# A vision tower of four layers on eight cores: one Block for a whole stage, and expert products inside the gates

## Chip, cores, metric

One Trainium2 chip, all 8 cores. Each core works on its own 4 of the 32 images with the same program; nothing passes between the cores. The metric is the device time of one launch in microseconds, that of the slowest core, as the median of several runs.

## What is computed

An image gives 37 tokens of 256 values. Four layers follow, each an attention-like part and an expert part, both added to the stream `h` (`_L0_tok_ref` makes the tokens):

```python
h = h + _L0_attn_ref(_layernorm(h), ...)   # gated running sums
h = h + _L0_ffn_ref(_layernorm(h), ...)    # 8 linear experts, the best 2 summed
h = h + _L1_attn_ref(_layernorm(h), ...)   # latent attention, 8 heads
h = h + _L1_ffn_ref(_layernorm(h), ...)    # 8 linear experts (+2 null), 2 weighted
h = h + _L2_attn_ref(_layernorm(h), ...)   # state space
h = h + _L2_ffn_ref(_layernorm(h), ...)    # 16-head attention, then 8 MLP experts
h = h + _L3_attn_ref(_layernorm(h), ...)   # gated running sums
h = h + _L3_ffn_ref(_layernorm(h), ...)    # soft mixture of 8 MLP experts
```

The expert parts that matter here: a gate chooses two experts for each token,

```python
logits = flat @ router_weight.T + router_bias
_, topk_idx = jax.lax.top_k(jax.nn.softmax(logits, axis=-1), 2)
y = jnp.einsum('th,ehk->tek', flat, weight) + bias[None]
out = jnp.take_along_axis(y, topk_idx[:, :, None], axis=1).sum(axis=1)
```

and in layer 2 each expert is `gelu(xt @ W1 + b1) @ W2 + b2` with 1024 inner values, weighted by the gate. All is in fp32.

## The kernel before

**Shapes.** A core holds 4 sequences of 37 tokens, 148 in all (COLS), as two tiles of 74 rows. The stream is `m.h`, the normed activations turned with the channels on partitions are `m.xT` (two halves of 128 channels by 148 tokens). A matmul in fp32 shows as two records in the trace.

**Blocks.** Each part is a function with a Block of its own (`m.block()`, L138): `tokens`, `decayed_sums`, `gate`, `small_experts`, `latent_attention`, `gate`, `small_experts`, `state_space`, `small_head_attention`, `gate`, `experts_mlp`, `gated_sums`, `gated_output`, `slot_weights`, `soft_experts`, `store`, sixteen Blocks. In a Block each engine has its own program, and semaphores order them; at its end all engines meet before the next Block starts. Five times (after the experts of layers 0 and 1, after `state_space`, after `experts_mlp`, after `gated_output`) `m.end_stage()` (L91) also clears the semaphores used so far and lets all engines meet again. The five that precede a norm show in the trace under L93, the plain ends under the line of the function that follows or ends.

**A norm** (`Normalise`, L270): VectorE takes the statistics (L286, L289, L291), GpSimd the power -1/2 (L330), VectorE subtracts and scales (L307), TensorE transposes (L342), ScalarE and VectorE copy the two halves to `m.xT` (L357, L324). TensorE's program begins with `m.keep_warm(11)` (L132), 11 matmuls on a tile of zeros whose result nobody reads.

**The gate** (L554): TensorE makes the logits (L586), then `m.keep_warm(14)`, then waits for the weights and transposes them (L592). VectorE does softmax and top 2 in small linked steps (L617 to L637), ScalarE the exponential (L599) and the copy of the turned weights to `wtsT` (L601).

**The linear experts** (`small_experts`, L680): TensorE spreads each expert's weights over 128 partitions with a matmul of 8 rows (L700), adds the biases (L703), then for each of the 8 experts VectorE multiplies `m.xT` with the spread weight (L728, three buffers) and TensorE adds the product with the expert's matrix in one PSUM bank (L711, 4 matmuls each). ScalarE copies the sum (L657), TensorE turns it back (L663), VectorE adds it to `h` (L673).

**The MLP of layer 2** (`experts_mlp`, L1399): the spread (L1434) and biases (L1437); ScalarE copies all shares to SBUF (L1474). For each expert TensorE raises in 8 pieces (L1459, 16 matmuls), ScalarE applies gelu (L1481), VectorE multiplies with the share (L1498), TensorE lowers the expert before (L1445). GpSimd squares the slot embeddings for layer 3 beside it from the Block's start (`SlotRows.pool`, L1527), VectorE sums the squares after expert 1 (L1534).

**Layer 3's experts**: `slot_weights` ends with the transposes of `csum` (L1912) and their copy; `soft_experts` begins with two bias products (L2049) and the raise of expert 0 in four pairs (L2061), whose results ScalarE and VectorE split in parts (L2151, L2183).

**`state_space`**: GpSimd scales the output matrix `wo` with the norm's weights (L1306) right after its own part of the norm.

Expert matrices come through a ring of four SBUF buffers (`m.load_item`, L119), 2 MB an item, loaded by the SP queue well before they are read.

## Time and profile before

| | us |
|---|---|
| median of 3 runs | 527.25 |
| the three runs | 526.63, 527.25, 554.13 |
| the profiled execution | 527.56 |
| span of its slowest core (core 0) | 525.8 |
| span of its fastest core (core 1) | 517.6 |

The profile is that of core 0 in one execution. Its time lies 1.8 us above the span: that is what comes before the first and after the last instruction. Engines: PE is TensorE's matmul, PEld its weight load, DVE VectorE, ACT ScalarE, POOL GpSimd, SP SyncE, which issues DMAs. PEclk is the clock that TensorE was granted, 1.00 for 2.4 GHz and 0.50 for 1.2 GHz. In a row of the timeline the bracket tells how long the engine had stood idle and what ended it; "PEq" followed by a line is a sequencer's event, here the end of a Block.

### The profile page before, as it was taken

How to read it: one execution, taken by the hardware profiler on the slowest of the kernel's cores; microseconds unless marked ns; L12 is line 12 of the kernel's file. 1: busy time of each engine (PE TensorE's matmuls, PEld its weight loads, DVE VectorE, ACT ScalarE, POOL GpSimd, SP SyncE). 2: the span in 40 equal slices, each digit the busy share in tenths (PEclk: the TensorE clock that was granted, in tenths of full speed). 3: DMA queues.
4: the chain of work that ended last, by engine and by line, in shares of the span. 5: the costliest groups of instructions: out<-in, count | busy, mean ns of one | idle time of the engine just before them, and what ended most of it. 6: DMA issues, size and time to landing. Idle time of an engine off the chain costs nothing. (4 is left out here: it accounts for less than half of the span.)

```text
span 525.8 us, 8775 instructions; the slowest of 8 cores (517.6 to 525.8 us)
## 1 busy us (share of the span) xinstructions
PE 472.8 (90%) x3396; PEld 421.9 (80%) x3396; DVE 207.0 (39%) x521; ACT 193.5 (37%) x428; POOL 46.4 (9%) x48
## 2 busy tenths in 40 slices
PE   7897979997997889999987967978999999999995
PEld 6656957797565789999976856567999999999995
DVE  1573242334634542632311964454433333243321
ACT  3311012002732415343506420358564555555440
POOL 0170000001003003100000440120000000000000
PEclk8999895788759997999998887989999999999999
DMA  8990088006300000388782000000004224130000
GB/s 214 306 299 4 1 261 303 1 0 205 140 0 2 1 1 2 107 268 265 237 286 120 1 0 0 1 0 2 2 1 161 63 99 161 25 136 2 1 1 12
DMA packets 7233, 48.55 MB, mean 92 GB/s; under 512 B 852, under 2 KB 1384, under 8 KB 1800
## 3 DMA queue, kind: packets, MB, share of 16 engines
q1 hardware_dynamic: 6996, 47.75, 27.6%
q8 instruction: 27, 0.44, 0.3%
q10 hardware_dynamic: 196, 0.24, 0.2%
q14 instruction: 14, 0.11, 0.1%
HBM read 47.83 MB, written 0.15 MB: 91 GB/s over the span
## 5 line engine op out<-in xcount | busy, mean ns | idle before, releaser
L132 PE MATMUL ps<-warm 128*128 128x128 f32 x390 | 59.5, 316 | 14.2 <-PEq L93 8.9
L132 PEld LDWEIGHTS ps<-warm 128*128 128x128 f32 x390 | 55.6, 227 | 18.2 <-issue 16.9
L2160 ACT ACTIVATE l3f_hid<-ps,l3f_mean_scale 128x512 f32<-128x512 f32 x64 | 44.3, 692 | 53.5 <-PE ps L2085 53.5
L2095 PE MATMUL ps<-l3f_combT,l3f_hid 128*128 128x37 f32 x512 | 61.4, 278 | 0.0
L2095 PEld LDWEIGHTS ps<-l3f_combT,l3f_hid 128*128 128x128 f32 x512 | 59.8, 192 | 0.0
L2183 DVE SCALAR_TENSOR_TENSOR l3f_upT<-ps,pack_l3f,l3f_upT 128x148 fp32r<-128x148 f32 x64 | 20.8, 368 | 65.3 <-ACT l3f_upT L2151 65.3
L2061 PE MATMUL ps<-xT,ring 128*128 128x148 f32 x256 | 38.9, 296 | 0.8 <-DVE l3f_upT L2183 0.8
L2105 PE MATMUL ps<-l3f_backT,ring 128*128 128x148 f32 x256 | 38.5, 295 | 0.7 <-DVE l3f_backT L2192 0.7
L2073 PEld LDWEIGHTS ps<-l3f_ident,l3f_upT 128*111 128x111 f32 x256 | 35.0, 177 | 5.1 <-DVE l3f_upT L2183 1.5
L2151 ACT ACTIVATE l3f_upT<-ps,pack_l3f 128x296 fp32r<-128x296 f32 x64 | 29.2, 512 | 18.3 <-PE ps L2061 18.1
L1498 DVE TENSOR_TENSOR l2m_hid<-l2m_act_out,l2m_share 128x148 f32<-128x148 f32 x64 | 20.0, 313 | 39.9 <-ACT l2m_act_out L1481 39.6
L1459 PE MATMUL ps<-xT,ring 128*128 128x148 f32 x256 | 35.5, 300 | 0.0
L1459 PEld LDWEIGHTS ps<-xT,ring 128*128 128x128 f32 x256 | 34.6, 200 | 0.3 <-issue 0.3
L2061 PEld LDWEIGHTS ps<-xT,ring 128*128 128x128 f32 x256 | 33.7, 190 | 1.2 <-DVE l3f_upT L2183 1.0
L2105 PEld LDWEIGHTS ps<-l3f_backT,ring 128*128 128x128 f32 x256 | 33.9, 190 | 0.8 <-issue 0.7
L2073 PE MATMUL ps<-l3f_ident,l3f_upT 128*111 128x128 f32 x256 | 33.2, 252 | 1.3 <-DVE l3f_upT L2183 1.3
L1445 PE MATMUL ps<-l2m_hid,ring 128*128 128x148 f32 x256 | 33.4, 289 | 0.0
L1445 PEld LDWEIGHTS ps<-l2m_hid,ring 128*128 128x128 f32 x256 | 32.7, 190 | 0.0
L2085 PE MATMUL ps<-l3f_up,l3f_to_slots 111*128 111x512 f32 x64 | 31.2, 488 | 0.0
L1481 ACT ACTIVATE l2m_act_out<-ps,pack_l2f 128x148 f32<-128x148 f32 x64 | 24.5, 383 | 15.6 <-PE ps L1459 9.5
L2137 DVE CAST l3f_up<-ps 111x512 fp32r<-111x512 f32 x32 | 22.0, 687 | 18.2 <-PE ps L2073 18.1
L2192 DVE COPY l3f_backT<-ps 128x296 f32<-128x296 f32 x32 | 15.0, 467 | 23.3 <-PE ps L2095 23.3
(432 smaller groups left out, 670.6 us busy)
## 6 DMA issues: line engine op xcount, KB each, us to landing
ring<-in_experts_dram SPq DMA_DIRECT2D x36, 1024.0 KB, 8.6
pack_l2a<-in_pack_l2a_dram SPq DMA_DIRECT2D x1, 1684.0 KB, 23.3
pack_l<-in_pack_l_dram SPq DMA_DIRECT2D x1, 1662.0 KB, 17.1
pack_l3a<-in_pack_l3a_dram SPq DMA_DIRECT2D x1, 1299.0 KB, 11.1
pack_l2f<-in_pack_l2f_dram SPq DMA_DIRECT2D x1, 1072.0 KB, 21.6
pack_l3f<-in_pack_l3f_dram SPq DMA_DIRECT2D x1, 1058.0 KB, 13.2
pack_l0a<-in_pack_l0a_dram SPq DMA_DIRECT2D x1, 1025.0 KB, 12.3
tok_w<-in_tok_w_dram SPq DMA_DIRECT2D x2, 384.0 KB, 7.3
```

The costliest lines, as they stand in the source:

```text
L132: self.nc.tensor.matmul(self.ps[:, bank, :128], self.warm[:, :], self.warm[:, :], start=True, stop=True)
L1445: mm = nc.tensor.matmul(back.sums[:, d, :], w2(e)[:, f, d * 128:(d + 1) * 128], hid[:, e % 2, f, :], start=False, stop=(e == E - 1 and f = ...
L1459: mm = nc.tensor.matmul(m.ps[:, up_bank(c), :COLS], w1(e)[:, k, f * 128:(f + 1) * 128], m.xT[:, k, :], start=(k == 0), stop=(k == KD - 1))
L1481: nc.scalar.activation(act_out[:, c % 4, :], m.ps[:, up_bank(c), :COLS], ACT.Gelu_apprx_tanh, bias=b1[:, e, f:f + 1]).then_inc(S["gelued"], 1)
L2061: mm = nc.tensor.matmul(raised_token(e, f), w1(e)[:, k, f * 128:(f + 1) * 128], m.xT[:, k, :], start=(k == 0), stop=(k == KD - 1))
L2073: mm = nc.tensor.matmul(m.ps[:STACK, 2 + half, q * 128:(q + 1) * 128], upT[:, e % 2, half * KH + q, s, :, :].rearrange("p c t -> p (c t)") ...
L2085: nc.tensor.matmul(m.ps[:, half, :], to_slots[:STACK, e, s, :], up[:, n % 2, half * HALF:(half + 1) * HALF], start=True, stop=True).then_i ...
L2095: mm = nc.tensor.matmul(m.ps[:, 6, f * T:(f + 1) * T], hid[:, n % 2, f * 128:(f + 1) * 128], combT[:, e, s * T:(s + 1) * T], start=True, s ...
L2105: mm = nc.tensor.matmul(back.sums[:, d, :], w2(e)[:, f, d * 128:(d + 1) * 128], backT[:, e % 2, f, :], start=False, stop=(e == E - 1 and f ...
L2137: copy(up[:, n % 2, half * HALF:(half + 1) * HALF], m.ps[:STACK, 2 + half, :]).then_inc(up_kept[half], 1)
L2151: nc.scalar.activation(upT[:, e % 2, f, :, 0:PARTS:2, :], src, ACT.Identity, bias=b1[:, e, f:f + 1]).then_inc(S["high"], 1)
L2160: nc.scalar.activation(hid[:, n % 2, half * HALF:(half + 1) * HALF], m.ps[:, half, :], ACT.Gelu, scale=mean_scale[:, e, s:s + 1]).then_inc ...
```

## The change

- One Block now spans a whole stage. `m.stages()` opens it, `m.block()` hands it out again and `m.scope()` keeps the tiles of a function until the stage ends. Six stages: layer 0 with the tokens; layer 1; `state_space`; layer 2's attention and experts; `layer3_attention`; layer 3's experts with the store. `end_stage()` is called twice, after layer 1 and after layer 2.
- Where a Block's end ordered two parts, a wait on a semaphore does it: `m.stream_ready` names the semaphore of the last addition to the stream, and the next norm's VectorE program, SP in `decayed_sums` and the engines of `store` wait for it; `m.weights_ready` the same for `wtsT`; `m.slots_ready` for the results of `slot_weights`.
- In the gates of layers 0 and 1 the warm-up of 14 gives way to the plain products of experts 0 to 2 (12 matmuls), kept in three banks; ScalarE copies them to SBUF. Later VectorE scales them with the spread weights, sums them, and adds the sum to that of the other five experts in one step that replaces ScalarE's copy. The row of products is five experts long.
- In the gate of layer 2 it gives way to the raise of expert 0 (16 matmuls, three pieces to a bank), and ScalarE applies gelu straight into `hid`. The shares are multiplied on in two steps of four pieces. The row begins with expert 1, behind the copy of the shares.
- VectorE instead of ScalarE copies the turned weights.
- GpSimd scales `wo` beside the experts of layer 1 instead of in `state_space`, and squares the slots after the first weighing of the MLP instead of at its start.
- `soft_experts` raises expert 0 ahead of its bias products, and `csum` is turned in bank 6 instead of 4.
- Patches, embedding matrix and position rows of `tokens` lie in the last two ring buffers.

```diff
+    def stages(self):
+        self.stream_ready = None
+        with ExitStack() as self.tiles:
+            with self.nc.Block(no_gpsimd_drain=True) as self.shared:
+                yield
+    @contextmanager
     def block(self):
-        return self.nc.Block(no_gpsimd_drain=True)
+        yield self.shared
+    @contextmanager
...
+        if self.source_ready is not None:
+            dve.wait_ge(*self.source_ready)
...
-                m.keep_warm(14)
+                early.tensor_early(pe)
...
-                act.wait_ge(turned, 1)
-                nc.scalar.activation(wtsT[:, :], m.ps[:8, 1, :COLS], ACT.Copy).then_inc(kept, 1)
+                early.scalar_early(act)
...
+                def keep_turned():
+                    dve.wait_ge(turned, 1)
+                    m.weights_ready = (kept, 1)
+                    nc.vector.tensor_copy(wtsT[:, :], m.ps[:8, 1, :COLS]).then_inc(kept, 1)
...
+def scale_state_space_output(nc, m, pool, after, count):
+    wo, norm_w = m.w["l2a_wo"], m.w["l2a_norm_w"]
+    m.wait_loaded(pool, "l2a")
+    pool.wait_ge(after, count)
+    nc.gpsimd.tensor_tensor(wo, wo, over(norm_w, D), ALU.mult).then_inc(m.sem("l2a_wo_scaled"), 1)
...
+    def tensor_early(self, pe):
+        m = self.m
+        for half in range(2):
+            m.wait_item(pe, self.item, half)
+        for e in range(self.EARLY):
+            for d in range(KD):
+                for k in range(KD):
+                    mm = self.nc.tensor.matmul(self.early_product(e)[:, d, :], self.ew[:, k, e, d * 128:(d + 1) * 128], m.xT[:, k, :],
+                                               start=(k == 0), stop=(k == KD - 1))
+            mm.then_inc(self.early, 1)
...
+    def scalar_early(self, act):
+        for e in range(self.EARLY):
+            act.wait_ge(self.early, e + 1)
+            self.nc.scalar.activation(self.shared[:, e, :, :], self.early_product(e), ACT.Copy).then_inc(self.early_kept, 1)
...
+        late = range(self.EARLY, E)
+        spread_order = (2, 3, 4, 5, 6, 7, 0, 1)
...
+                def scale_early(e):
+                    wait_spread(dve, e)
+                    dve.wait_ge(self.early_kept, e + 1)
+                    nc.vector.tensor_tensor(shared[:, e, :, :], shared[:, e, :, :], each(m.wide(0, E)[:, e, :], KD),
+                                            ALU.mult).then_inc(self.scaled, 1)
+                def sum_early(e):
+                    dve.wait_ge(self.scaled, e + 1)
+                    if e >= 2:
+                        dve.wait_ge(self.summed, e - 1)
+                    nc.vector.tensor_tensor(shared[:, 0, :, :], shared[:, 0, :, :], shared[:, e, :, :],
+                                            ALU.add).then_inc(self.summed, 1)
+                weigh(0)
+                weigh(1)
+                weigh(2)
+                scale_early(0)
+                weigh(3)
+                scale_early(1)
+                weigh(4)
+                scale_early(2)
+                sum_early(1)
+                sum_early(2)
+                dve.wait_ge(self.summed, self.EARLY - 1)
+                dve.wait_ge(self.multiplied, len(late))
+                nc.vector.tensor_tensor(back.kept[:, :, :], back.sums, shared[:, 0, :, :], ALU.add).then_inc(back.copied, 1)
                 back.vector_add(dve)
...
+    def raised_in(self, c):
+        if c < KF:
+            return self.m.ps[:, self.EARLY_BANK + c // 3, c % 3 * COLS:(c % 3 + 1) * COLS]
+        return self.m.ps[:, (4 + c) % self.UP_BANKS, :COLS]
+    def tensor_raise(self, pe, e, f):
+        c = e * KF + f
+        for k in range(KD):
+            mm = self.nc.tensor.matmul(self.raised_in(c), self.w1(e)[:, k, f * 128:(f + 1) * 128], self.m.xT[:, k, :],
+                                       start=(k == 0), stop=(k == KD - 1))
+        mm.then_inc(self.S["raised"], 1)
+    def tensor_early(self, pe):
+        self.m.wait_item(pe, self.FIRST, 0)
+        for f in range(KF):
+            self.tensor_raise(pe, 0, f)
+    def scalar_early(self, act):
+        b1 = self.m.w["l2m_b1"]
+        self.m.wait_loaded(act, "l2f")
+        for f in range(KF):
+            act.wait_ge(self.S["raised"], min(f // 3 * 3 + 3, KF))
+            self.nc.scalar.activation(self.hid[:, 0, f, :], self.raised_in(f), ACT.Gelu_apprx_tanh,
+                                      bias=b1[:, 0, f:f + 1]).then_inc(self.S["gelued"], 1)
+    def run(self):
+        nc, m, wtsT, beside, share, act_out, hid, back, S, FIRST = (
+            self.nc, self.m, self.wtsT, self.beside, self.share, self.act_out, self.hid, self.back, self.S, self.FIRST)
...
+                pe.wait_ge(S["share_kept"], 1)
+                for e in range(1, E):
...
+                dve.wait_ge(S["gelued"], KF)
+                for half in range(2):
+                    own = hid[:, 0, half * KF // 2:(half + 1) * KF // 2, :]
+                    nc.vector.tensor_tensor(own, own, each(share[:, 0, :], KF // 2), ALU.mult).then_inc(S["weighed"], KF // 2)
...
+    def pool(self, pool, after, count):
         m, slots = self.m, self.m.w["l3f_slots"]
+        pool.wait_ge(after, count)
...
+                pe.wait_ge(combT_kept, TILES)
                 for pair in range(KH):
                     raise_pair(0, pair)
+                m.wait_loaded(pe, "rows16")
+                pe.wait_ge(combT_kept, 2 * TILES)
+                pe.wait_ge(csumT_kept, 1)
+                for d in range(KD):
+                    nc.tensor.matmul(back.sums[:, d, :], b2[:, d * 128:(d + 1) * 128], csumT[:, :], start=(d == 0),
+                                     stop=False, skip_group_check=True)
                 pe.wait_ge(ident_rounded, 1)
+                for kept in to_slots_kept:
+                    pe.wait_ge(kept, E // 2)
                 turn(0)
...
+                        with m.stages():
+                            tokens(nc, m, dram, matrices)
+                            ups.signals()
+                            decayed_sums(nc, m, dram, ups, matrices)
+                            selecting_experts(nc, m, "l0f", 0, 8, False)
+                    with m.stages():
+                        latent_attention(nc, m, ups)
+                        selecting_experts(nc, m, "l1f", 1, 10, True)
                     m.end_stage()
-                    latent_attention(nc, m, ups)
-                    selecting_experts(nc, m, "l1f", 1, 10, True)
-                    m.end_stage()
-                state_space(nc, m, dram)
+                with m.stages():
+                    state_space(nc, m, dram)
+                with m.stages():
+                    layer2_ffn(nc, m, slotsT)
                 m.end_stage()
-                layer2_ffn(nc, m, slotsT)
-                m.end_stage()
-            layer3_attention(nc, m, dram)
-            m.end_stage()
-        layer3_ffn(nc, m, slotsT)
-        store(nc, m, out)
+            with m.stages():
+                layer3_attention(nc, m, dram)
+        with m.stages():
+            layer3_ffn(nc, m, slotsT)
+            store(nc, m, out)
```

## Rows read from the trace of the kernel before

**Rows 1.** The page: section 1, and one group of section 5
```profile
PE 472.8 (90%) x3396; PEld 421.9 (80%) x3396; DVE 207.0 (39%) x521; ACT 193.5 (37%) x428; POOL 46.4 (9%) x48
...
L1481 ACT ACTIVATE l2m_act_out<-ps,pack_l2f 128x148 f32<-128x148 f32 x64 | 24.5, 383 | 15.6 <-PE ps L1459 9.5
```

**Rows 2.** The cores: span and mean granted clock
```profile
core 0: 525.8 us, clock 0.920
core 1: 517.6 us, clock 0.939
```

**Rows 3.** Line L286, first statistics of a norm: idle before it (us, times)
```profile
  PEq L93: 5.6, 5
  PEq L990: 0.4, 1
```

**Rows 4.** Timeline, layer 0: start, length, engine, operation [idle before <-releaser]
```profile
48.30 3.37 PE L132 MATMUL ps<-warm 128*128 128x128 f32 x28
48.56 0.17 DVE L617 TENSOR_TENSOR l0fg_ex<-ps,pack_rows 74x16 f32<-74x16 f32 x1 [0.85 <-PE ps L586]
48.77 0.17 DVE L618 TENSOR_REDUCE l0fg_mx<-l0fg_ex 74x2 f32<-74x16 f32 x1
...
50.23 0.17 DVE L630 TENSOR_SCALAR l0f_wts<-l0fg_rest 74x16 f32<-74x16 f32 x1
...
51.51 0.29 PE L592 MATMUL ps<-ident,l0f_wts 74*8 74x74 f32 x2
...
52.49 2.25 PE L700 MATMUL ps<-l0f_wtsT,pack_rows 8*128 8x148 f32 x16 [0.69 <-PEq L579]
...
61.24 0.46 DVE L728 TENSOR_TENSOR l0fe_xw<-xT,ps 128x296 f32<-128x296 f32 x1 [0.55 <-PE ps L711]
62.25 0.46 DVE L728 TENSOR_TENSOR l0fe_xw<-xT,ps 128x296 f32<-128x296 f32 x1 [0.54 <-PE ps L711]
```

**Rows 5.** Stretches: us, busy of five engines (count), PEclk, DMA share, GB/s
```profile
199.80:206.60 6.80, 6.80 (x29) 6.51 (x29) 0.94 (x3) 3.59 (x5) 2.71 (x1) 0.51 0.01 2
216.50:269.00 52.50, 52.50 (x422) 52.50 (x421) 17.12 (x56) 20.67 (x52) 1.06 (x1) 1.00 0.79 243
...
361.50:515.00 153.50, 153.50 (x1273) 149.82 (x1272) 53.06 (x119) 81.27 (x152) 0.00 (x0) 1.00 0.15 56
```

**Rows 6.** Timeline, layer 2 MLP
```profile
198.36 0.69 DVE L1490 TENSOR_TENSOR h<-h,xn 74x512 f32<-74x512 f32 x1 [1.29 <-PEq L579]
198.36 3.03 PE L1434 MATMUL ps<-l2m_wtsT,pack_rows 8*128 8x148 f32 x16 [0.69 <-PEq L579]
198.38 4.13 POOL L1527 TENSOR_TENSOR l3s_scratch<-pack_l3f 128x2048 f32<-128x2048 f32 x1
...
201.80 1.16 ACT L1474 ACTIVATE l2m_share<-ps 128x1184 f32<-128x1184 f32 x1 [3.80 <-PE ps L1434]
...
216.53 4.19 PE L1459 MATMUL ps<-xT,ring 128*128 128x148 f32 x32
...
220.56 4.19 PE L1445 MATMUL ps<-l2m_hid,ring 128*128 128x148 f32 x32
```

**Rows 7.** Timeline, slot_weights into soft_experts
```profile
352.13 0.29 PE L1912 MATMUL ps<-ident,l3c_csum 74*8 74x74 f32 x2 [0.42 <-DVE l3c_csum L1971]
...
354.00 2.28 PE L2061 MATMUL ps<-xT,ring 128*128 128x148 f32 x16
```

**Rows 8.** Timeline, norms of layer 1 and of state_space
```profile
70.22 0.73 DVE L307 TENSOR_SCALAR xn<-h,l1a_ln_mv,l1a_ln_rstd 74x256 f32<-74x256 f32 x2 [0.81 <-POOL l1a_ln_rstd L330]
...
126.01 1.89 POOL L1306 TENSOR_TENSOR pack_l2a<-pack_l2a 128x1024 f32<-128x1024 f32 x1
126.07 2.30 DVE L307 TENSOR_SCALAR xn<-h,l2a_ln_mv,l2a_ln_rstd 74x256 f32<-74x256 f32 x2 [0.81 <-POOL l2a_ln_rstd L330]
```

**Rows 9.** Timeline, the end
```profile
521.41 0.87 DVE L676 SCALAR_TENSOR_TENSOR h<-ps,l3f_out_scale,h 74x256 f32<-74x256 f32 x2 [5.59 <-PE ps L663]
522.63 1.15 SPq L2227 DMA_DIRECT2D out_dram<-h  x2
```

More of the change, by code:

```diff
@@ L1 @@
-from contextlib import ExitStack
+from contextlib import ExitStack, contextmanager
 from math import prod
@@ L199, in tokens @@
     K = 6
-    with ExitStack() as ctx:
-        patches = m.sbuf(ctx, "tok_patches", [128, K, COLS])
-        w = m.sbuf(ctx, "tok_w", [128, K, D])
-        rows = m.sbuf(ctx, "tok_rows", [PAD_ROWS, 2, D])
+    with m.scope() as ctx:
+        last = m.ring[RING - 1][:, :]
+        patches = last[:, :K * COLS].rearrange("p (k n) -> p k n", k=K)
+        w = last[:, K * COLS:K * (COLS + D)].rearrange("p (k d) -> p k d", k=K)
+        rows = m.ring[RING - 2][:PAD_ROWS, :2 * D].rearrange("p (i d) -> p i d", i=2)
         base, pos = rows[:ROWS, 0, :], rows[:ROWS, 1, :]
@@ L415, in _ @@
             def _(sp):
+                sp.wait_ge(*norm.source_ready)
                 m.load_item(sp, 0)
@@ new lines, with __init__, early_product @@
+class SmallExperts:
+    EARLY_BANKS = (6, 7, 5)
+    EARLY = len(EARLY_BANKS)
+    def __init__(self, nc, m, ctx, name, group, item, wtsT):
+        self.nc, self.m, self.group, self.item, self.wtsT = nc, m, group, item, wtsT
+        self.xw = m.sbuf(ctx, name + "_xw", [128, 3, KD, COLS])
+        self.shared = m.sbuf(ctx, name + "_shared", [128, self.EARLY, KD, COLS])
+        self.back = TurnBack(nc, m, ctx, name, 4, 5)
+        self.early, self.early_kept, self.spread_out, self.weighed, self.multiplied, self.scaled, self.summed = (m.sem(f"{name}_{n}") for n in (
+            "early", "early_kept", "spread_out", "weighed", "multiplied", "scaled", "summed"))
+        self.ew = m.ring[item % RING][:, :].rearrange("p (k e n) -> p k e n", k=KD, e=E)
+    def early_product(self, e):
+        return self.m.ps[:, self.EARLY_BANKS[e], :KD * COLS].rearrange("p (d n) -> p d n", d=KD)
+    def tensor_early(self, pe):
[13 more added lines that the diff above has]
+    def run(self):
+        nc, m, group, item, wtsT, xw, back, shared, ew = (self.nc, self.m, self.group, self.item, self.wtsT, self.xw, self.back,
+                                                          self.shared, self.ew)
@@ L704, in _ @@
                                      stop=False, skip_group_check=True)
-                for half in range(2):
-                    m.wait_item(pe, item, half)
-                for e in range(E):
-                    pe.wait_ge(weighed, e + 1)
+                for n, e in enumerate(late):
+                    pe.wait_ge(self.weighed, n + 1)
                     for k in range(KD):
@@ L715, in _, with weigh @@
                 back.tensor_turn(pe)
-            @block.scalar
-            def _(act):
-                act.wait_ge(multiplied, E)
-                back.scalar_copy(act)
             @block.vector
             def _(dve):
-                for e in range(E):
-                    dve.wait_ge(spread_out, e - e % 2 + 2)
-                    if e >= 3:
-                        dve.wait_ge(multiplied, e - 2)
-                    nc.vector.tensor_tensor(xw[:, e % 3, :, :], m.xT[:, :, :], each(m.wide(0, E)[:, e, :], KD),
-                                            ALU.mult).then_inc(weighed, 1)
+                def weigh(n):
+                    e = late[n]
+                    wait_spread(dve, e)
+                    if n >= 3:
+                        dve.wait_ge(self.multiplied, n - 2)
+                    nc.vector.tensor_tensor(xw[:, n % 3, :, :], m.xT[:, :, :], each(m.wide(0, E)[:, e, :], KD),
+                                            ALU.mult).then_inc(self.weighed, 1)
@@ L730, in _ @@
                 back.vector_add(dve)
+            if group == "l1f":
+                @block.gpsimd
+                def _(pool):
+                    scale_state_space_output(nc, m, pool, self.weighed, 2)
 def selecting_experts(nc, m, name, item, n_exp, weighted):
-    with ExitStack() as ctx:
+    with m.scope() as ctx:
         wts = m.sbuf(ctx, name + "_wts", [ROWS, TILES, 8])
         wtsT = m.sbuf(ctx, name + "_wtsT", [8, COLS])
-        gate(nc, m, name + "g", name, n_exp, wts, wtsT, weighted)
-        small_experts(nc, m, name + "e", name, item, wts, wtsT)
+        experts = SmallExperts(nc, m, ctx, name + "e", name, item, wtsT)
+        gate(nc, m, name + "g", name, n_exp, wts, wtsT, weighted, experts)
+        experts.run()
@@ L1505, in _ @@
             def _(pool):
-                beside.pool(pool)
+                beside.pool(pool, S["weighed"], 1)
 class SlotRows:
@@ L1567, in layer2_ffn @@
     small_head_attention(nc, m, m.dram)
-    with ExitStack() as ctx:
+    with m.scope() as ctx:
         wts = m.sbuf(ctx, "l2m_wts", [ROWS, TILES, 8])
         wtsT = m.sbuf(ctx, "l2m_wtsT", [8, COLS])
-        gate(nc, m, "l2g", "l2f", 8, wts, wtsT, True, src=m.xn, affine=m.w["l2f_ln2"])
-        experts_mlp(nc, m, wts, wtsT, SlotRows(nc, m, ctx, slotsT))
+        experts = ExpertsMlp(nc, m, ctx, wtsT, SlotRows(nc, m, ctx, slotsT))
+        gate(nc, m, "l2g", "l2f", 8, wts, wtsT, True, experts, src=m.xn, affine=m.w["l2f_ln2"])
+        experts.run()
 def gated_sums(nc, m, dram, gT):
@@ L2046, in _ @@
             def _(pe):
-                m.wait_loaded(pe, "rows16")
-                for d in range(KD):
-                    nc.tensor.matmul(back.sums[:, d, :], b2[:, d * 128:(d + 1) * 128], csumT[:, :], start=(d == 0),
-                                     stop=False, skip_group_check=True)
                 def raise_pair(e, pair):
```

136 lines of the change are left out of this document (67 added, 69 removed).

## The prediction

> **What bounds the kernel now.** I read the page first, then the cores, the stretches, and the timeline around each seam between two stages. The slowest core spans 525.8 us [rows 2] and TensorE is busy for 90% of it, VectorE for 39%, ScalarE for 37% [rows 1]. Two long stretches are bound by TensorE alone: the layer 2 MLP (216.5 to 269 us, busy all 52.5 us) and the last MLP (361.5 to 515 us, busy all 153.5 us), both at the full clock, 2.4 GHz [rows 5]. What is taken from TensorE's work there is gained in full. Elsewhere a chain through VectorE sets the pace: the last addition into the stream, a Block's end, the statistics of the next norm. Before the ten norms VectorE stood idle behind a Block's end; the five ends that also clear semaphores took 5.6 us together, each of the five plain ones 0.4 us (0.39 in the rows of the timeline) [rows 3]. The cores do the same work but differ: core 0 needs 525.8 us at a mean clock of 0.920, core 1 517.6 us at 0.939 [rows 2]. A mean of 0.920 is 0.16 of 525.8 us, 84 us, at 1.2 GHz, and 0.939 is 63 us: 21 us more at half clock costs 8.2 us, 0.39 us each. They lie outside the two long stretches; 199.8 to 206.6 us, with the first work of the layer 2 MLP in it, ran at 0.51 on average [rows 5].
>
> **The change, part by part.** I work on the profiled execution (527.56 us, 1.8 us of it outside the span); it stands 0.3 us above the median of the runs shown, 527.25.
>
> *Seams.* Ten of fifteen inner Block ends go. Five of them stand before a norm: tokens, decayed_sums, latent_attention, small_head_attention and gated_sums. What comes in their place is a wait of VectorE on its own last addition; such waits sit between L617 and L618, where the second starts 0.04 us after the first ends (48.56 + 0.17 to 48.77) [rows 4]. So 0.39 - 0.05 = 0.34 us each, 1.7 us. Nothing else is late there: the warm-up matmuls of the next norm can start as soon as TensorE's last product is out. Three of the five ends with end_stage (after the experts of layer 0, after state_space, after gated_output) become plain: 5.6 / 5 = 1.12, so 0.7 us each, 2.2 us. The seam soft_experts to store: the additions are over at 521.41 + 0.87 = 522.28, the stores are issued at 522.63 [rows 9]; 0.25 us goes. Bounds for all of this: 3 us (an own wait costs as much as half a seam) and 5 us. I take 4.1.
>
> *The gates of layers 0 and 1.* Before, TensorE runs 14 warm-up matmuls (28 records, 3.37 us from 48.30), so the transposes of the weights start at 51.51 although the weights were ready at 50.23 + 0.17 [rows 4]. Now it makes three experts' plain products there: 12 matmuls, 24 records. A record of 128 x 148 costs what 32 of them show in the MLP, 4.03 us / 32 = 0.126 us (the raise begins at 216.53 and the next product at 220.56, so 4.03) [rows 6]; 24 are 3.02 us, so the transposes come 3.37 - 3.02 = 0.35 us sooner in layer 0, and hardly sooner in layer 1, whose weights take five more small steps on VectorE. The seam from the gate to the experts is one of the ten; I give it the 0.34 us of the others, within the 0.69 us that TensorE is idle before the spread at 52.49 [rows 4]. The copy of the turned weights moves from ScalarE to VectorE at equal cost. Together 0.35 + 2 x 0.34 = 1.0 us; bounds 0.3 and 1.7.
>
> *The expert products.* Before, eight experts in a row pace TensorE: VectorE's weighing, which waits for TensorE, starts at 61.24 and again at 62.25, 1.01 us an expert at full clock [rows 4]. Five remain in the row; 3 x 1.01 x 2 layers = 6.1 us. VectorE now has five weighings, three scalings, two sums and the closing sum, eleven of at most 0.46 us [rows 4] = 5.1 us, beside some 2.5 us of spreading and 5.05 us of products; it waits for TensorE and not the reverse. ScalarE's three copies lie in the gate, behind the exponential, where it had nothing to do. If this cover failed, by the nearest rows, each layer would lose up to 3 x 0.46 = 1.4 us. The closing sum takes the place of ScalarE's copy at equal cost. Bounds: 4 and 7 us (more than 6.1 where products that go would have run at half clock). I take 6.1.
>
> *The MLP of layer 2.* Its gate gets the whole raise of expert 0: 32 records, 4.03 us, in place of the warm-up's 3.37. In layer 0 the transposes start 51.51 - 48.30 = 3.2 us after the warm-up began [rows 4]; behind the raise it is 4.03, 0.8 us later. The seam gives 0.34 back, so the spread starts 0.5 us later than at 198.36 [rows 6]. After it TensorE must wait for the copy of the shares (1.16 us on ScalarE [rows 6]), which until now lay beside the raise of expert 0. At full clock expert 1's raise started 2.5 + 4.03 = 6.5 us after the start of the spread, and will start 0.5 + 2.0 + 0.1 + 1.16 = 3.8 us after it: 2.7 us won. In this trace 199.8 to 206.6 ran at half clock [rows 5]; with the clock left where it is, TensorE is 28.6 records ahead at 206.5, 3.6 us. I take 3.0; bounds 1.5 (the wait for the shares lasts 1.2 us longer) and 4.5. ScalarE's eight gelus, 0.383 us each [rows 1], are done before the shares are asked for.
>
> *The seam into soft_experts.* TensorE cannot pass its own queue: the transposes of csum at 352.13 (0.29 us) stay ahead. But the first raises follow them at 352.45 instead of 354.00 [rows 7], and what they wait for (half of combT) is long there; the bias products, which stood first in soft_experts, move behind the raises, where TensorE waited for VectorE's splits anyway. ScalarE's and VectorE's last work of slot_weights ends before the first split is due. 1.5 us; bounds 0.7 and 2.
>
> *Scaling of wo.* In state_space GpSimd multiplies 128 x 1024 for 1.89 us from 126.01 on; beside it VectorE's two subtractions take 2.30 us, against 0.73 us in the norm of layer 1 [rows 8]. The multiplication now lies in the experts of layer 1. That is 1.57 us on the chain, but on core 0 the warm-up matmuls, at half clock there, hold the transposes until nearly the same moment. 0.5 us; bounds 0 and 1.57. In its new place it lies beside weighings that read one operand from PSUM; even a stall of 1.9 us leaves VectorE ahead of TensorE.
>
> *GpSimd's squares of the slots* (4.13 us from 198.38 [rows 6]) now start after the first weighing, beside VectorE's weighings of hid. The row for the two side by side shows no loss: VectorE's sum at 198.36 took 0.69 us while GpSimd ran [rows 6]. The Trainium skill speaks against it ("SBUF — State Buffer", its part on the shared port pair): a VectorE tensor_tensor with both inputs in SBUF and a GpSimd operation that reads SBUF exclude each other, and the second waits for the whole of the first. By that rule expert 1's weighings would stand still for most of GpSimd's time; the trace neither agrees nor refutes, since the two started together. By the row the sum stays; by the rule it stays too if the stall is covered, and otherwise it is the second rival. The cover: TensorE has the raise of expert 1 and the lowering of expert 0, 8.1 us, before it needs a weighing of expert 1.
>
> *At nothing:* the patches and tok_w in the ring (loads and order are the same; SP waits for the tokens' last store, which the seam made it do too), and the turning of csum in another bank.
>
> Sum: 4.1 + 1.0 + 6.1 + 3.0 + 1.5 + 0.5 = 16.2 us. 527.56 - 16.2 = 511.4; less the 0.3 us to the median, 511.
>
> **The rivals.** *The clock is dealt better.* Core 0 had the most time at half clock [rows 2]. If every place moves, the slowest core may come out like core 1: 8 us less, 503. For: there is less idle time. Against: eight cores draw, and the slowest is what counts.
>
> *GpSimd's squares stall the weighings, uncovered:* they take 4.13 us [rows 6] and begin while VectorE still weighs the second half of expert 0, for which I allow 0.7 us; 3.4 us of standing still, 514.5. For: 1.57 us lost beside GpSimd in the norm of state_space [rows 8]. Against: the cover above.
>
> *The seams cost the same in another form:* the waits on several semaphores in each engine's own queue take what the Block's end took. The seams' 4.1 us and the 0.7 us at the gates fall away, 516. Against: 0.04 us between L617 and L618.
>
> *Slower: TensorE's clock.* TensorE now runs its warm-up matmuls up to 0.85 us ahead and then stands still just before the transposes; behind the gates low work (transposes, eight-row spreads, the wait for the shares) comes in one piece. If the clock then drops to 1.2 GHz in products that bind, each microsecond at half clock costs up to half a microsecond. To eat 16.2 us it takes 32 us more at half clock than the 84 us now; beyond that point it is slower, with 45 us more 533. For: 199.8 to 206.6 at half clock follows such low work [rows 5]. Against: the early products keep TensorE as busy as the warm-up did, and there are only three gates.
>
> **How the numbers follow.** The forecast 0.63 (own range 508 to 514), the better clock 0.13, the stall 0.11, seams that cost the same 0.09, the slower clock 0.04. 504 to 517 us holds the forecast and the second and third rival, 0.83, and leaves out the other two. A change of 2% (10.5 us) is about what a measurement can tell from none; the bound is 516.7. Faster by over 2%: all of the first three and most of the fourth, 0.87; within 2%: 0.10; slower: 0.03.
>
> **What would show it.** Right: before the norms at the five removed seams VectorE is idle under 0.1 us; in layers 0 and 1 forty product records instead of 64 stand between spread and turn; expert 1's raise starts some 4 us after the spread; the first raise of soft_experts comes right behind the turn of csum; the subtractions in state_space take 0.73 us. Wrong: VectorE's weighings wait while TensorE is idle, or the slowest core's mean clock is under 0.90. Above 517 us one of these must show.

## The result and the profile after

| | before | after |
|---|---|---|
| median (all runs) | 528.75 us (526.63 to 554.13, 4 runs) | 514.79 us (509.49 to 581.32, 4 runs) |
| profiled execution | 527.56 us | 512.66 us |
| its slowest core | 525.8 us, clock 0.920 | 510.9 us, clock 0.924 |
| its eight cores, mean span | 521.5 us | 505.4 us |

The ratio is 0.973, interval 0.966 to 0.979: faster. One execution of each kernel, 554.13 and 581.32 us, fell in a slow state (in the second the cores of one die had a mean grant of 0.765 to 0.787 only); such executions are in no ratio here, and without them the medians are 527.25 and 512.66 us.

The page of after, section 1 and the group of the gelu and of the weighings in layer 2, against [rows 1]:

```profile
PE 462.7 (91%) x3312; PEld 412.3 (81%) x3312; DVE 209.8 (41%) x524; ACT 192.9 (38%) x429; POOL 46.4 (9%) x48
...
L1625 DVE TENSOR_TENSOR l2m_hid<-l2m_act_out,l2m_share 128x148 f32<-128x148 f32 x56 | 19.8, 362 | 31.0 <-ACT l2m_act_out L1604 30.8
...
L1604 ACT ACTIVATE l2m_act_out<-ps,pack_l2f 128x148 f32<-128x148 f32 x56 | 21.0, 383 | 16.7 <-PE ps L1532 9.4
```

84 records of TensorE are gone: three gates' warm-up, 28 each. The records of experts are the same in number but for their places. Line L305 is what L286 was, the first statistics of a norm; its idle time on core 0, against [rows 3]:

```profile
  PEq L93: 3.1, 2
  PEq L144: 1.2, 3
```

Two ends that clear semaphores are left (3.1 us) and three plain ones of 0.4 us. Before the other norms no idle time is printed at all. The two that are left got dearer: before the norm of state_space VectorE is idle for 1.62 us and was for 1.11 (core 0, first the kernel before, then after), before the norm of gated_sums for 1.48 and was for 1.18:

```profile
124.10 0.75 DVE L286 BATCH_NORM_STATS2 l2a_ln_stats<-h 74x6 f32<-74x256 f32 x2 [1.11 <-PEq L93]
```

```profile
116.00 0.75 DVE L305 BATCH_NORM_STATS2 l2a_ln_stats<-h 74x6 f32<-74x256 f32 x2 [1.62 <-PEq L93]
```

Layer 0 after, on core 3 at full clock, to be read against [rows 4]:

```profile
45.43 3.27 PE L742 MATMUL ps<-xT,ring 128*128 128x148 f32 x24
46.72 0.42 ACT L749 ACTIVATE l0fe_shared<-ps 128x296 f32<-128x296 f32 x1 [0.20 <-PE ps L742]
47.35 0.17 DVE L655 TENSOR_SCALAR l0f_wts<-l0fg_rest 74x16 f32<-74x16 f32 x1
...
48.53 0.29 PE L613 MATMUL ps<-ident,l0f_wts 74*8 74x74 f32 x2
48.86 0.30 DVE L652 COPY l0f_wtsT<-ps 8x148 f32<-8x148 f32 x1 [1.34 <-PE ps L613]
49.31 2.25 PE L773 MATMUL ps<-l0f_wtsT,pack_rows 8*128 8x148 f32 x16 [0.48 <-DVE l0f_wtsT L652]
...
51.99 5.30 PE L782 MATMUL ps<-l0fe_xw,ring 128*128 128x148 f32 x40
...
57.40 0.47 DVE L823 TENSOR_TENSOR l0fe_sumsT<-ps,l0fe_shared 128x296 f32<-128x296 f32 x1 [1.24 <-PE ps L782]
```

The early products (24 records) stand where the warm-up stood; between spread and turn are 40 records and not 64, and they run without a gap. The spread waits 0.48 us behind the copy of the turned weights, where it had waited 0.69 behind a Block's end.

Layer 2's MLP after (core 0), against [rows 6]:

```profile
193.20 0.29 PE L613 MATMUL ps<-ident,l2m_wts 74*8 74x74 f32 x2
...
193.98 2.25 PE L1566 MATMUL ps<-l2m_wtsT,pack_rows 8*128 8x148 f32 x16 [0.48 <-DVE l2m_wtsT L652]
...
196.27 1.16 ACT L1598 ACTIVATE l2m_share<-ps 128x1184 f32<-128x1184 f32 x1 [2.20 <-PE ps L1566]
...
197.47 5.97 PE L1532 MATMUL ps<-xT,ring 128*128 128x148 f32 x32 [0.74 <-ACT l2m_share L1598]
...
198.41 4.02 POOL L1655 TENSOR_TENSOR l3s_scratch<-pack_l3f 128x2048 f32<-128x2048 f32 x1
...
199.48 4.76 DVE L1625 TENSOR_TENSOR l2m_hid<-l2m_act_out,l2m_share 128x148 f32<-128x148 f32 x8 [0.51 <-ACT l2m_act_out L1604]
...
202.69 1.21 ACT L1604 ACTIVATE l2m_act_out<-ps,pack_l2f 128x148 f32<-128x148 f32 x4 [1.03 <-DVE l2m_hid L1625]
203.28 4.19 PE L1577 MATMUL ps<-l2m_hid,ring 128*128 128x148 f32 x32
```

Expert 1's raise starts 197.47 - 193.98 = 3.49 us after the spread began. VectorE's eight weighings take 4.76 us, and nearly all of the excess is the first of them, which stands beside GpSimd's squares. It is the longest in the view of their line (durations in ns: shortest, median, longest):

```profile
L1625 DVE TENSOR_TENSOR l2m_hid<-l2m_act_out,l2m_share x56: 297/314/3116, 199.5 to 254.0; 128x148 f32<-128x148 f32 x56
```

ScalarE waits 1.03 us for it, and TensorE goes from expert 1's raise to the lowering without waiting. The raise itself lasts 5.97 us, not 4.19: it runs partly at 1.2 GHz.

The seam into soft_experts (core 0), against [rows 7]:

```profile
339.38 0.29 PE L2044 MATMUL ps<-ident,l3c_csum 74*8 74x74 f32 x2 [0.16 <-DVE l3c_csum L2103]
339.51 2.23 PE L2189 MATMUL ps<-xT,ring 128*128 128x148 f32 x16
...
344.77 0.77 PE L2246 MATMUL ps<-l3f_csumT,pack_rows 8*128 8x148 f32 x4
```

The raise comes 0.13 us after the turn of csum, and had come 1.87 us after it. The norm of state_space (core 0), against [rows 8]:

```profile
116.00 4.32 PE L132 MATMUL ps<-warm 128*128 128x128 f32 x22 [2.35 <-PEq L93]
...
117.97 0.73 DVE L326 TENSOR_SCALAR xn<-h,l2a_ln_mv,l2a_ln_rstd 74x256 f32<-74x256 f32 x2 [0.81 <-POOL l2a_ln_rstd L349]
120.16 0.42 PE L361 MATMUL ps<-ident,xn 74*128 74x74 f32 x4
120.62 0.31 DVE L343 COPY xT<-ps 128x148 f32<-128x148 f32 x1 [1.92 <-PE ps L361]
```

The subtractions take 0.73 us, not 2.30, and on this core nothing comes of it: the warm-up at half clock holds the transposes until 120.16. The end, against [rows 9]:

```profile
506.90 0.87 DVE L704 SCALAR_TENSOR_TENSOR h<-ps,l3f_out_scale,h 74x256 f32<-74x256 f32 x2 [5.59 <-PE ps L690]
507.80 1.15 SPq L2365 DMA_DIRECT2D out_dram<-h  x2
```

**Where the time went, by stage.** The slowest core is a bad witness, since one more stretch at half clock moves it as much as an edit does. So I cut each profiled execution at the first statistics of each norm, on every core, and take the mean over the eight cores (a stage is named by the norm at its head; range over the cores in brackets). The last three columns are the experiments of the next section.

| stage | before | after | after again | late products | late raise | seams back |
|---|---|---|---|---|---|---|
| tokens | 15.4 (13.8-16.7) | 13.7 (13.3-14.2) | 13.8 | 13.9 | 14.2 | 14.1 |
| decayed_sums | 28.3 | 27.9 | 27.9 | 27.9 | 27.9 | 28.6 |
| gate and experts 0 | 23.6 (22.3-25.6) | 20.6 (18.3-23.3) | 19.9 (18.3-21.6) | 23.2 (21.3-24.7) | 19.3 | 21.2 (19.5-22.9) |
| latent attention | 31.9 | 31.3 | 31.2 | 31.0 | 31.5 | 32.2 |
| gate and experts 1 | 24.3 (22.2-25.6) | 22.2 (21.2-22.9) | 22.0 (21.1-22.9) | 24.9 (24.2-25.9) | 21.6 | 21.1 (19.4-22.8) |
| state_space | 35.7 (35.3-37.0) | 34.0 (32.9-34.6) | 34.0 (33.0-36.2) | 33.7 | 33.4 | 34.2 |
| small_head_attention | 28.8 | 29.2 (28.4-34.2) | 29.2 (28.5-34.2) | 29.2 | 28.5 | 28.9 |
| gate 2 and MLP | 82.5 (80.9-84.1) | 80.4 (80.2-81.9) | 80.5 (80.2-81.9) | 80.4 | 82.8 (81.4-84.3) | 82.1 (82.0-82.3) |
| gated_sums | 43.0 | 42.7 | 42.3 | 42.3 | 42.3 | 42.0 |
| gated_output | 9.6 (7.6-10.0) | 7.4 (7.0-7.5) | 7.4 | 7.3 | 7.1 | 9.7 (7.6-11.5) |
| layer 3 MLP, store | 198.4 | 196.0 | 196.0 | 196.3 | 196.6 | 197.8 |
| span | 521.5 | 505.4 | 504.1 | 510.1 | 505.4 | 512.0 |

Within a row the cores don't scatter, they stand on steps: gate and experts 0 lasts 18.3 us on a core that kept the full clock, 19.9, 21.6 or 23.3 us on others. One step is about 1.7 us.

### The profile page after: what moved, and what is told of

Read it like the earlier page. It is cut to its first block and busy times, and to the rows that moved or that the text cites. A ratio compares the mean times of both kernels' runs of the same rounds, so it can differ in the third digit from the quotient of the medians.

```text
span 510.9 us, 8440 instructions; the slowest of 8 cores (500.8 to 510.9 us)
## 1 busy us (share of the span) xinstructions
PE 462.7 (91%) x3312; PEld 412.3 (81%) x3312; DVE 209.8 (41%) x524; ACT 192.9 (38%) x429; POOL 46.4 (9%) x48
## 2 busy tenths in 40 slices
DMA packets 7231, 48.53 MB, mean 95 GB/s; under 512 B 852, under 2 KB 1384, under 8 KB 1800
## 5 line engine op out<-in xcount | busy, mean ns | idle before, releaser
L132 PE MATMUL ps<-warm 128*128 128x128 f32 x306 | 48.4, 322 | 8.6 <-PEq L93 4.6
L132 PEld LDWEIGHTS ps<-warm 128*128 128x128 f32 x306 | 46.0, 234 | 11.1 <-issue 9.4
L2189 PE MATMUL ps<-xT,ring 128*128 128x148 f32 x256 | 38.9, 296 | 0.8 <-DVE l3f_upT L2321 0.8
L1532 PE MATMUL ps<-xT,ring 128*128 128x148 f32 x256 | 37.1, 308 | 0.7 <-ACT l2m_share L1598 0.7
L1532 PEld LDWEIGHTS ps<-xT,ring 128*128 128x128 f32 x256 | 36.0, 206 | 1.0 <-ACT l2m_share L1598 1.0
L2189 PEld LDWEIGHTS ps<-xT,ring 128*128 128x128 f32 x256 | 33.8, 191 | 1.0 <-DVE l3f_upT L2321 1.0
L1577 PE MATMUL ps<-l2m_hid,ring 128*128 128x148 f32 x256 | 33.4, 289 | 0.0
L2213 PE MATMUL ps<-l3f_up,l3f_to_slots 111*128 111x512 f32 x64 | 31.3, 489 | 0.0
L1604 ACT ACTIVATE l2m_act_out<-ps,pack_l2f 128x148 f32<-128x148 f32 x56 | 21.0, 383 | 16.7 <-PE ps L1532 9.4
L376 ACT ACTIVATE xT<-ps 128x148 f32<-128x148 f32 x6 | 1.8, 293 | 62.1 <-PE ps L361 62.1
## 6 DMA issues: line engine op xcount, KB each, us to landing
pack_l<-in_pack_l_dram SPq DMA_DIRECT2D x1, 1662.0 KB, 16.7
pack_l3f<-in_pack_l3f_dram SPq DMA_DIRECT2D x1, 1058.0 KB, 14.2
```

Source lines behind the costliest of these rows:

```text
L132: self.nc.tensor.matmul(self.ps[:, bank, :128], self.warm[:, :], self.warm[:, :], start=True, stop=True)
L1532: mm = self.nc.tensor.matmul(self.raised_in(c), self.w1(e)[:, k, f * 128:(f + 1) * 128], self.m.xT[:, k, :], start=(k == 0), stop=(k == KD ...
L1577: mm = nc.tensor.matmul(back.sums[:, d, :], self.w2(e)[:, f, d * 128:(d + 1) * 128], hid[:, e % 2, f, :], start=False, stop=(e == E - 1 an ...
L1604: nc.scalar.activation(act_out[:, c % 4, :], self.raised_in(c), ACT.Gelu_apprx_tanh, bias=b1[:, e, f:f + 1]).then_inc(S["gelued"], 1)
L2189: mm = nc.tensor.matmul(raised_token(e, f), w1(e)[:, k, f * 128:(f + 1) * 128], m.xT[:, k, :], start=(k == 0), stop=(k == KD - 1))
L2213: nc.tensor.matmul(m.ps[:, half, :], to_slots[:STACK, e, s, :], up[:, n % 2, half * HALF:(half + 1) * HALF], start=True, stop=True).then_i ...
```

## The experiments

The theory: the gain is a sum of early work (products, raise) and of seams that are gone, each worth what the prediction gives it. The rivals: the gain is a better deal of the clock, or the early work and the seams cost the same in another form. Four kernels ran on one chip, beside the same runs of the kernel before (527.2 us median of 7). All four compute the whole reference.

**1. The changed kernel again.** No edit.

> The changed kernel once more, as the level for the others of this batch on the same chip: 0.966 to 0.979 of the kernel before, some 511 to 516 us on the slowest core, with the same lines as in its first profile (stage lengths of a core at the same clock within 0.3 us, expert 0's raise ahead of the transposes). If the gain lay mainly in how the clock fell in the first runs, the ratio comes out above 0.98 here.

514.62 us median of 5 (508.67 to 515.95); ratio 0.9745, interval 0.968 to 0.981. The mean over its cores is 504.1 us, 1.3 us from the first profile, though the slowest core is another (core 7, 512.0 us at 0.920; core 0 has 501.7 at 0.946):

```profile
core 0: 501.7 us, clock 0.946
...
core 7: 512.0 us, clock 0.920
```

So the gain is there again (the interval reaches just past the 0.98 that the expectation names), and the rival of a lucky first run falls. The two cores do the same work and differ by 10.3 us.

**2. Late products.** All eight experts of layers 0 and 1 behind the gate again:

```
-    EARLY_BANKS = (6, 7, 5)
+    EARLY_BANKS = ()
...
-        for half in range(2):
-            m.wait_item(pe, self.item, half)
+        m.keep_warm(14)
...
-                nc.vector.tensor_tensor(back.kept[:, :, :], back.sums, shared[:, 0, :, :], ALU.add).then_inc(back.copied, 1)
+                nc.vector.tensor_copy(back.kept[:, :, :], back.sums).then_inc(back.copied, 1)
```

(and the weighings in a plain row, the waits for the expert's weights ahead of them)

> The changed kernel without the three early products in the gates of layers 0 and 1: the 14 warm-up matmuls are back behind the scores and all eight experts are weighed and multiplied behind the gate. Sum theory: 3 experts x 1.01 us x 2 gates are back on the path, 6.1 us later than the changed kernel (bounds 4 to 7), about 517 to 521 us; the stretch from the norm of gate 0 to the norm of latent attention and that from the norm of gate 1 to the norm of the state space each grow by about 3 us, and the five products on late experts become eight (7.8 and 5.3 us become some 8 to 12 us). Rival (VectorE's three scalings, two additions and the closing sum cost what PE saves): under 2 us in all. Clock rival: the stages' lengths grow by under 1 us on cores with the same granted clock in them, and the time moves only with the clock.

518.56 us median of 4 (517.14 to 529.17); ratio 0.9841, interval 0.980 to 0.988, against 0.9745 for the changed kernel beside it. By stage: gate and experts 0 at full clock last 21.3 us against 18.3, 3.0 us; as a mean over the cores 23.2 against 20.25 (mean of the two profiles of after), 2.95 us. Gate and experts 1: 24.85 against 22.1, 2.7 us. Together 5.7 us where the prediction has 6.1. The view of the timeline, core 2 at full clock:

```profile
52.20 8.32 PE L783 MATMUL ps<-l0fe_xw,ring 128*128 128x148 f32 x64
...
54.59 0.46 DVE L796 TENSOR_TENSOR l0fe_xw<-xT,ps 128x296 f32<-128x296 f32 x1 [0.54 <-PE ps L783]
55.59 0.46 DVE L796 TENSOR_TENSOR l0fe_xw<-xT,ps 128x296 f32<-128x296 f32 x1 [0.55 <-PE ps L783]
```

8.32 - 5.30 = 3.02 us more between spread and turn, and VectorE's weighing comes every 1.00 us, waiting for TensorE. The rival (VectorE's scalings and sums cost what TensorE saves) falls.

**3. Late raise.** Expert 0's raise in layer 2 behind the spread:

```
     def tensor_early(self, pe):
-        self.m.wait_item(pe, self.FIRST, 0)
-        for f in range(KF):
-            self.tensor_raise(pe, 0, f)
+        self.m.keep_warm(14)
...
+                m.wait_item(pe, FIRST, 0)
+                for f in range(KF):
+                    self.tensor_raise(pe, 0, f)
                 pe.wait_ge(S["share_kept"], 1)
```

(its gelus follow the copy of the shares on ScalarE)

> The changed kernel with expert 0's raise and gelu of layer 2 taken out of the gate (14 warm-up matmuls stand there again) and put behind the spread and the bias products, ahead of the wait for the share; the whole-expert scalings stay. Sum theory: the raise lasts 5.95 us where it stands in the gate beside VectorE's chain, and comes on the path less the time that PE waits there anyway for the share (0.74 us): at full clock 32 products x 0.065 us = some 2.5 to 3 us later than the changed kernel, 513 to 519 us in all; the stage from the MLP's gate to layer 3's norm grows by 2 to 3.6 us. Rival (the raise in the gate was paid for by the half clock that it meets, so that nothing was won): the stage grows by under 1 us.

The times of the whole kernel don't decide: of its four executions (510.15 to 525.87 us) two count, 511.62 and 510.15 us, under the 513 to 519 us expected and inside the spread of the changed kernel, and the mean over the cores is 505.4 us, 0.65 above the mean of the two profiles of after. The stage decides, since all the rest is the same code: gate 2 and MLP last 82.8 us against 80.45, 2.35 us more; its lowest, 81.4, lies above the 80.2 to 80.3 that seven of eight cores need in each profile of after (the eighth, one step further, 81.9). What hides this in the span is the clock in the other stages: small_head_attention happened to have no core at 34.2, gate and experts 0 has a mean of 19.3 against 20.25.

The expectation spoke of 2 to 3.6 us and has 2.35. (Its 0.065 us a product is half of what a record takes, 0.126 us by [rows 6]; 32 of them less the wait of 0.74 us are 3.3 us.) But the steps tell more than the mean. Without the early raise the stage lasts 81.4 us on four cores and 84.2 on the others; with it, 80.2 on seven of eight. The windows around the spread (columns as in [rows 5]), first late raise on core 3 (81.4), then after on core 3 (80.2):

```profile
185.00:190.00 5.00, 5.00 (x40) 4.85 (x39) 0.00 (x0) 2.76 (x4) 0.00 (x0) 1.00 0.00 0
190.00:195.00 5.00, 4.91 (x38) 4.56 (x37) 2.37 (x3) 3.19 (x12) 2.05 (x2) 1.00 0.00 0
```

```profile
185.00:190.00 5.00, 3.77 (x30) 3.34 (x29) 1.10 (x3) 2.98 (x8) 0.00 (x0) 1.00 0.01 3
190.00:195.00 5.00, 5.00 (x28) 5.00 (x28) 4.49 (x4) 1.56 (x5) 4.08 (x2) 0.66 0.00 0
```

With the late raise TensorE is busy through the ten microseconds and the clock stays at 2.4 GHz on this core. With the early raise it has small work and a wait between the two raises (3.77 of 5 us busy), and the following five microseconds are granted 0.66: in both profiles of after no core came through this stage at full clock. That the wait brings the drop is argued from the order of the two and not shown apart; four cores with the late raise, without that wait, fell too. Early work wins 1.2 us against a core that had kept its clock without it (81.4 to 80.2), and 4.0 against one that hadn't (84.2 to 80.2).

**4. Seams back.** Each part has its own Block again and three stages their end, the early work stays:

```
-            with self.nc.Block(no_gpsimd_drain=True) as self.shared:
-                yield
+            yield
...
-        yield self.shared
+        with self.nc.Block(no_gpsimd_drain=True) as block:
+            yield block
```

(and m.end_stage() after the experts of layer 0, after state_space and after layer3_attention)

> The changed kernel with a Block of its own for every part again and with the three ends of stage (semaphores cleared, barrier of all engines) back where they were; all early work stays. Sum theory: 5 plain ends x 0.34 + 3 x 1.1 + 0.25 for the store + the ends inside the two gates and the MLP (3 x 0.34) = 6.1 us later than the changed kernel, some 517 to 521 us; VectorE's first statistics of each norm again stand behind PEq with 0.39 us (plain) or 1.1 us. Rival (seams cost the same in another form, a wait of the semaphores in place of the barrier): under 2 us later.

518.55 us median of 4 (517.89 to 551.24); ratio 0.9846, interval 0.981 to 0.989. The mean over the cores is 512.0 us, 7.25 above the mean of the two profiles of after (504.75). Line L305 on core 0:

```profile
  PEq L93: 5.7, 5
  PEq L148: 1.9, 5
```

7.6 us of idle time before ten norms, against 3.1 + 1.2 = 4.3 with shared Blocks. The sum theory stands and "another form" falls. Three places gave more than their term. Into soft_experts, on core 0:

```profile
339.73 0.29 PE L2044 MATMUL ps<-ident,l3c_csum 74*8 74x74 f32 x2 [0.45 <-DVE l3c_csum L2103]
341.08 2.25 PE L2189 MATMUL ps<-xT,ring 128*128 128x148 f32 x16 [1.07 <-PEq L148]
```

the raise comes 1.35 us after the turn of csum, against 0.13: of the 1.74 us won there 1.22 belong to the Block's end and the rest, 0.52, to the order of raise and bias products. Gate 2 and MLP lasts 82.05 us against 80.45, 1.6 us for one plain end of 0.34: with the seams back all eight cores have a mean grant of 0.96 there, with shared Blocks seven of eight have 0.98, and at 0.96 the kernels differ by 0.1 to 0.4 us (81.9 against 82.0 to 82.3). And gated_output lasts 9.7 us against 7.4, though at full clock (7.6 against 7.0) only 0.6 us lie between the two kernels: 1.7 us of the 2.3 is half clock. Seven of eight cores have a mean grant of 0.58 to 0.76 in this stage with the seams back and 0.73 to 0.77 before, against 0.84 to 0.87, or 1.00, after.

One stage goes the other way: gate and experts 1 is faster with its seams back (21.1 against 22.1 us). At equal clock the two kernels stand level (21.1 and 22.7 us against 21.2 and 22.8): the plain end saved, 0.34 us, is spent on the end of layer 1, which clears semaphores in both kernels and costs 1.62 us with shared Blocks against 1.16 with its own (core 0). The 1.0 us of the mean is clock. Three cores keep the full clock with the seams back and need 19.4 us; in the four profiles with shared Blocks (after, again, late products, late raise) all 32 cores fell at least once in this stage, whether the early products were there or not. With a Block for each part (before, seams back) 5 of 16 kept it. How the shared Block brings this is not shown.

## Why the prediction was right, and where it was off

The forecast, 511 us, lies 3.8 us under 514.79, the median of all four executions, and 1.7 under 512.66, that of the three that count; the sum of 16.2 us stands against 14.9 on the slowest cores of the two profiled executions and 16.2 (first profile) or 17.4 us (second) on the mean of the cores.

The sum came out better than its parts. With each term put in the stage where it lies, and against the mean of the two profiles of after, gate and experts 0 was to give 4.4 us and gave 3.3, gate and experts 1 was to give 3.4 and gave 2.2, gate 2 and MLP 3.0 and 2.05. Tokens, gated_output and layer 3 together were to give 2.8 us and gave 6.3. Two errors of over 3 us, by the grants most of both in the clock, cancel: that part of the agreement is luck.

- **Seams, 4.1 us, with 1.0 for the gates'.** Mechanism shown. Undoing all of them costs 7.25 us on the mean of the cores, where 6.1 were expected; the bare idle time before norms is 3.3 us of it. The terms for a plain end (0.39 before, nothing printed after, [rows 3]) and for an end that loses its clearing of semaphores (0.7) fit: decayed_sums 28.0 to 27.7, small_head_attention 28.8 to 28.5 us, gated_output at full clock 7.6 to 7.0. Two things were missed. The two ends that still clear semaphores cost 3.1 us where they had cost 2.3, a loss of 0.8 us for which I had no term. And gated_output, to which I gave 0.7 us, gave 2.2: the rest is less half clock in it. For the transposes of layer 0's gate I gave 0.35 us and they won 0.1: they start 3.10 us after the early products (45.43 to 48.53), and had started 3.21 after the warm-up.
- **Expert products, 6.1 us.** 5.7 us by experiment 2. Nothing of VectorE's scalings came onto the path.
- **The MLP of layer 2, 3.0 us.** The raise starts 3.49 us after the spread (3.8 forecast). Undone, it costs 2.35 us; the stage as a whole gave 2.1, its seams among them. I had bounds of 1.5 to 4.5 and chose the value near full clock; what was wrong is the thought that the stretches at half clock would stay where they were or be no worse. The stretch behind the wait that the change puts between two raises now meets half clock on every core: expert 1's raise lasts 5.9 to 6.0 us on all sixteen of both profiles, against 4.19 at full clock.
- **Into soft_experts, 1.5 us.** 1.74 us by the two starts; the stage gave 2.4 with the store. I put the whole of it down to the order, and experiment 4 shows that 1.22 us are the Block's end, which I had therefore not counted among the seams. The sum was right and its parts were not.
- **Scaling of wo, 0.5 us, bounds 0 and 1.57.** The row shows 0.73 us for the subtractions, as forecast, and 0 on core 0 in time. state_space as a whole went from 35.7 to 34.0; at equal clock the steps give 35.3 to 34.5 us (granted 0.70 and 0.71) and 35.4 to 33.0 (0.81 and 0.79), so 0.8 where the warm-up holds the transposes and 2.4 where it doesn't, the seam's 0.7 within both. That leaves 0.1 and 1.7, about my two bounds. The kernel with its seams back has the scaling moved and the seam in place, and against the kernel before it says the same: 35.3 to 35.2 us at a grant of 0.71, 35.4 to 33.6 at 0.81 and 0.80.
- **GpSimd's squares.** The row on which I leaned (VectorE's sum took 0.69 us beside them, [rows 6]) misled, and the rival's premise came true: expert 1's first weighing lasts 3.12 us where the median is 0.31, so it stands still for 2.8 us, and it ends with GpSimd's multiplication (199.48 + 3.12 = 202.60 against 198.41 + 4.02 = 202.43). The Trainium skill's page "SBUF — State Buffer", in its part on the shared port pair, says that two such operations exclude each other, the one a VectorE tensor_tensor with both inputs in SBUF, the other a GpSimd operation that reads SBUF, and the trace agrees, as this weighing beside POOL L1655 shows; the longest weighing lasts 3.11 to 3.12 us on all eight cores. The cover that I named, the raise and the lowering on TensorE, held: on all eight cores the lowering follows the raise without a wait. So nothing of the 3.4 us of the rival came.
- **At nothing: tokens in the ring.** Missed. The stage of the tokens went from 15.4 to 13.7 us on the mean. Before, five cores of eight made some of their token products at half clock; after, none did, and in the four experiments one, one, two and none (again, late products, late raise, seams back). Only 0.34 of this 1.7 us, the seam, had a term; the other 1.4 cover most of what the MLP (1.0) and gate and experts 1 (1.2) fell short. That the ring is the cause is not shown: no run has the loads in their old place.
- **The rival of a slower clock** (0.04) saw two of its three places: behind the gates of layers 1 and 2 every core of after fell at least once. Its mechanism, low work in one piece, is not shown; in layer 1 the late products, with the warm-up in their place, fell on all eight cores too. In its size it was wrong. Time at half clock (twice what the mean grant lacks to 1.00, times the span), mean of the cores, went down, from 70.1 us to 65.5 and 63.0.
- **The rival of a better clock** (0.13) came true in part on the mean: those 4.6 and 7.1 us are worth 1.8 and 2.8 us at the 0.39 us each of the prediction, inside the 16.2 and 17.4. On the slowest core, which decides the measured time, it did not: 0.920 before, 0.924 and 0.920 in the two profiles of after, where that core has 77 and 82 us at half clock, 12 and 19 more than the mean. So the measured times stand above the 507 us that the mean of the cores would give.

What stays open: the scaling of wo, the squares of the slots (an earlier start would show what the stall costs), the tokens' loads in the ring and the order in soft_experts were not run apart; the 0.52 us for the last is a difference of two kernels and not an edit alone. The ends of Blocks and the clearing of semaphores were undone together, so the 7.25 us is not split between them but by the idle rows. Where the half clock falls, and why a shared Block moves it, is read from the grants and not shown by an edit. A version in which the raise of expert 1 need not wait for the shares was not measured.

## What to carry to other kernels

Work that needs none of the gate's result belongs into the gate's slack, and counts by what it takes out of the row that TensorE paces (1.0 us an expert here), as long as VectorE's extra steps start before TensorE asks for them. A seam between two parts of a program is priced by the engine that is idle behind it, and where warm-up matmuls follow it, by whether they hold the next transposes. Compare edits of a microsecond by stage and by core at the same granted clock: the slowest core of eight moved by 7 us between executions of one kernel (509.49 to 516.92), more than the four smallest terms of this sum together (6.0 us).

## What the hardware showed that I had not expected

The half clock comes in pieces. The stage gate and experts 0, with the same instructions, lasted 18.3, 19.9, 21.6 or 23.3 us on the cores of one execution at mean grants of 1.00, 0.91, 0.84 and 0.78: each piece costs about 1.7 us where TensorE or its warm-up is on the path. One piece more outweighs a seam of 0.34 us: gate and experts 1 is as a mean 1.0 us longer with shared Blocks than with its seams back. And an end that clears semaphores is not a fixed price: it cost VectorE 1.1 to 1.2 us in the kernel with five of them and 1.5 to 1.6 in the kernel with two.

In the tokens' stage it stood behind a long idle time of TensorE, though not behind each. The token products before, on cores 0, 3 and 1 (timeline):

```profile
8.24 7.09 PE L235 MATMUL ps<-tok_w,tok_patches 128*74 128x256 f32 x24 [2.09 <-DMA tok_w<-in_tok_w_dram]
```

```profile
7.42 5.50 PE L235 MATMUL ps<-tok_w,tok_patches 128*74 128x256 f32 x24 [1.40 <-DMA tok_w<-in_tok_w_dram]
```

```profile
8.42 5.40 PE L235 MATMUL ps<-tok_w,tok_patches 128*74 128x256 f32 x24 [2.86 <-DMA tok_w<-in_tok_w_dram]
```

Behind 2.09 us of waiting for the load the products ran at half clock from 8.24 on (7.09 us), behind 1.40 us at full clock (5.50), but so they did behind 2.86 us (5.40). In the six profiles nine of 48 cores fell here. They had waited 1.91 to 2.40 us; five others that had waited 2.12 to 2.88 us kept the full clock. So a long wait stood ahead of each fall, and the length of the wait alone doesn't decide.

After, the wait is shorter, 1.31 us as a mean of the cores against 1.99. The products start 0.43 us sooner (7.73 against 8.16), and the 26 records of warm-up ahead of them last 5.36 us against 5.11, but from 4.5 to 5.9 us in either kernel. Why, I can't say; in the kernel with its seams back no core fell in this stage, which speaks against the Blocks, though it is one profile.
